# Last stage of a four-stage convolution kernel: the normalised state's fp16 halves go SBUF to SBUF to 64 rows instead of through DRAM to 128

**Profiler page.** How to read it: one execution, slowest core, us unless ns; L and a number is a source line. 1 busy time by engine, 2 the same in 40 slices (tenths; PEclk the granted TensorE clock), 3 DMA queues, 4 the chain that set the end, 5 groups by cost and what they waited for, 6 DMA issues and landing times.

```text
span 772.3 us, 53924 instructions
## 1 busy us (share of the span) xinstructions
PE 520.5 (67%) x24648; PEld 397.9 (52%) x24648; DVE 561.6 (73%) x691; ACT 486.5 (63%) x837; POOL 362.6 (47%) x556
## 2 busy tenths in 40 slices
PE   4556666244899989535656416268886878787798
PEld 4446565144788877335655302135554545454455
DVE  4799999897442432599999899556875757576677
ACT  4469999490121221339999583257886968686786
POOL 3398882013555520069885006245465354545331
PEclk9859889758899999858898859768998989899999
DMA  8949999200599999609999600177999999999994
GB/s 335 414 167 393 397 396 393 81 1 4 194 333 338 407 405 404 230 23 392 394 396 372 247 1 0 54 234 272 303 403 314 380 340 298 365 280 391 319 407 186
DMA packets 46083, 217.49 MB, mean 282 GB/s; under 512 B 7120, under 2 KB 18896, under 8 KB 25552
## 3 DMA queue, kind: packets, MB, share of 16 engines
q1 hardware_dynamic: 36576, 210.06, 73.4%
q10 hardware_dynamic: 9216, 6.30, 2.7%
q0 software_dynamic: 240, 0.53, 0.2%
HBM read 202.18 MB, written 8.39 MB: 273 GB/s over the span
## 4 chain that ended last, share of the span: by engine, by line
PE 31%; DMA 24%; DVE 16%; issue 10%; ACT 10%; POOL 5%; ACTq 2%; SPq 1%; DVEq 0%; POOLq 0%
PE psum L903 11%; DMA wring<-in_pairs 8%; PE psum L1016 5%; PE psum L990 5%; PE psum L927 4%; DMA wring<-in_w 4%; DMA beyond<-state_a 4%; ACT signs L519 4%; DMA split<-signs 4%; ACT state_b L651 3%; DVE xn_ring L265 2%; ACTq L535 2%; POOL xn_ring L265 2%; DVE state_a L811 2%; PE psum L913 2%
## 5 line engine op out<-in xcount | busy, mean ns | idle before, releaser
L866 DVE TENSOR_TENSOR state_b<-psum,state_b 128x512 f32<-128x512 f32 x256 | 167.9, 687 | 81.4 <-ACT state_b L651 79.2
L903 PE MATMUL psum<-signs,near 64*32 64x96 f16 (+3 forms) x6528 | 127.2, 219 | 98.5 <-DMA beyond<-nothing 38.6
L651 ACT ACTIVATE state_b<-psum 128x512 f32<-128x512 f32 x256 | 145.8, 596 | 41.1 <-PE psum L990 36.9
L903 PEld LDWEIGHTS psum<-signs,near 64*32 64x32 f16 (+1 forms) x6528 | 114.2, 104 | 107.4 <-issue 107.0
L751 DVE TENSOR_REDUCE abs_sums<-wring 128x1 f32<-128x2048 f32 x64 | 142.9, 2276 | 0.1
L519 ACT ACTIVATE signs<-wring 128x2304 f16<-128x2304 f32 x64 | 135.0, 2110 | 0.0
L990 PE MATMUL psum<-signs,sel 64*128 64x512 f16 x516 | 96.7, 414 | 31.8 <-ACT state_b L651 14.4
L1016 PE MATMUL psum<-state_b,wring 128*32 128x32 f32 x8192 | 107.3, 204 | 9.6 <-issue 5.7
L1016 PEld LDWEIGHTS psum<-state_b,wring 128*32 128x32 f32 x8192 | 90.1, 116 | 39.3 <-issue 25.5
L903 PE MATMUL psum<-wring,near 64*32 64x96 f32 (+5 forms) x3264 | 96.2, 240 | 16.9 <-DMA beyond<-nothing 10.6
L903 PEld LDWEIGHTS psum<-wring,near 64*32 64x32 f32 (+1 forms) x3264 | 86.8, 108 | 23.9 <-issue 23.9
(11 more groups left out here) (150 smaller groups left out, 878.7 us busy)
## 6 DMA issues: line engine op xcount, KB each, us to landing
wring<-in_w SPq DMA_DIRECT2D x96, 1152.0 KB, 11.1
wring<-in_pairs SPq DMA_DIRECT2D x64, 1152.0 KB, 9.4
wring<-split SPq DMA_DIRECT2D x28, 256.0 KB, 5.3
state_a<-in_x SPq DMA_DIRECT2D x8, 512.0 KB, 9.8
out<-state_a SPq DMA_DIRECT2D x32, 128.0 KB, 9.1
beyond<-state_b ACTq DMA_DIRECT2D x112, 32.0 KB, 6.0
split<-signs SPq DMA_DIRECT2D x7, 512.0 KB, 9.1
beyond<-state_a ACTq DMA_DIRECT2D x56, 32.0 KB, 5.8
```

What stands on the lines that cost most here:

```text
L651: act.activation(left[:, n % LSLOTS, :], psum[:, n % ASLOTS, :], ACT.Copy, scale=1.0 / HALF_SCALE / HALF_SCALE).then_inc(left_made, 1)
L866: dve.tensor_tensor(feats[:, n % FSLOTS, :], psum[:, ASLOTS + n % BSLOTS, :], left[:, n % LSLOTS, :], ALU.mult).then_inc(feats_made, 1)
L903: last = pe.matmul(psum[g * B:(g + 1) * B, bank, (a * C) % 512:(a * C) % 512 + (b - a) * C], acts[q, j, s, k, :], weights[q, j, kind, s, ( ...
```

**Old kernel.**

- time, median of 3 runs: 770.95 us (763.79 to 778.37)
- the profiled execution's own time: 774.13 us
- its span: 772.3 us
- last stage's steps in the span: from 505.3 us to the end
- PE, DVE, ACT, POOL busy over the span: 67%, 73%, 63%, 47%
- 665 to 699 us (eight steps): PE busy 26.54, DVE 23.32, ACT 25.82, POOL 15.96 us; DMA 325 GB/s
- DMA issues, median to landing: pairs 1152 KB 9.4 us; split out 512 KB 9.1 us; split back 256 KB x28 5.3 us; out 128 KB x32 9.1 us
- granted TensorE clock, 630 to 633 / 633 to 636 / 636 to 639 us: 0.50 / 0.72 / 1.00

**Computes.**

```python
def _L3_conv_ref(x, weight, idx_a, idx_b):      # all 496 pairs of positions of a row of 32
    cross = x[..., idx_a] * x[..., idx_b]
    feat = jnp.concatenate([x, x * x, cross], axis=-1)
    return jnp.einsum('bcij,cijo->bcio', feat, weight)
...
x = x + _L3_conv_ref(_gn(x), L3_conv_weight, L3_conv_idx_a, L3_conv_idx_b)
```

**Patch.** The DRAM tensor goes. Each part's halves are sent from hi_lo straight to rows 0 to 63 of `parts`, in eight transfers of 64 KB (of 32 KB each for the halves of the first part). GpSimd makes two copies of 64 rows for each step, one for each side, where it made one of 128 rows. The second part is sent behind a refill, after step 1. The passage of later parts is issued at once after step 7 of a part, in place of the write there and the read-back after the next step. The result is stored once for each part (512 KB) instead of once for each two steps (128 KB), the last part still by two steps.

```diff
-            def put_split(i):
-                sp.wait_ge(hi_split, i + 1)
-                sp.wait_ge(lo_split, i + 1)
-                sp.dma_start(split[i].rearrange("k p n -> p k n"), hi_lo[:, i % 2, :, :]).then_inc(split_out[i], 16)
-            def get_parts(i):
-                sp.wait_ge(split_out[i], 16)
-                if i >= 2:
-                    sp.wait_ge(ring_made, (i - 1) * KPART)
-                for side in range(2):
-                    for k in range(2):
-                        first = (2 * side + k) * W
-                        sp.dma_start(parts[first:first + W, i % 2, :, :],
-                                     split[i, k].rearrange("(g w) n -> w g n", g=G)).then_inc(parts_in[i], 16)
...
+            def spread_part(i, cols, made, landed):
+                for k in range(2):
+                    sp.wait_ge(made[k], 1 if i == 0 else i + 1)
+                    for g in range(G):
+                        sp.dma_start(parts[k * W:(k + 1) * W, i % 2, g, cols],
+                                     hi_lo[g * W:(g + 1) * W, i % 2, k, cols]).then_inc(landed, 16)
+            spread_part(0, slice(0, PHALF), (hi_half, lo_half), half_in)
+            spread_part(0, slice(PHALF, PART), (hi_split, lo_split), parts_in[0])
+            def put_result(k, steps):
+                sp.wait_ge(result_made, 2 + (k + steps) // HALF)
+                cols = slice(k * C4 * B, (k + steps) * C4 * B)
+                sp.dma_start(out[:, cols], state_a[:, cols]).then_inc(out_sem, 16)
             for k in range(NK):
                 sp.wait_ge(mixed, PT * (k + 1))
                 if k + WSLOTS < NK:
                     load_pairs(k + WSLOTS)
                 grp = k // GROUP
-                if k % (2 * GROUP) == 2 * GROUP - 1 and (grp + 3) // 2 < V:
-                    put_split((grp + 3) // 2)
-                if k % (2 * GROUP) == 0 and 2 <= grp // 2 + 1 < V:
-                    get_parts(grp // 2 + 1)
...
+                if k == 1:
+                    spread_part(1, slice(0, PART), (hi_split, lo_split), parts_in[1])
+                following = (grp + 3) // 2
+                if k % (2 * GROUP) == 2 * GROUP - 1 and following < V:
+                    sp.wait_ge(ring_made, 2 * KPART * (following - 1))
+                    spread_part(following, slice(0, PART), (hi_split, lo_split), parts_in[following])
+                if k % KPART == HALF - 1 and k > HALF:
+                    put_result(k // KPART * KPART - KPART, KPART)
+                if k % HALF == 1 and k > NK - KPART + HALF:
+                    put_result(k - 1 - HALF, HALF)
...
-                pool.tensor_copy(ring[:, k % GROUP, :].rearrange("p (g n) -> p g n", g=G),
-                                 parts[:, k // KPART % 2, :, k % KPART * C4 * B:(k % KPART + 1) * C4 * B]).then_inc(ring_made, 1)
+                for side in range(2):
+                    if side:
+                        pool.wait_ge(ring_made, 2 * k + 1)
+                    pool.tensor_copy(ring[side * 2 * W:(side + 1) * 2 * W, k % GROUP, :].rearrange("p (g n) -> p g n", g=G),
+                                     parts[0:2 * W, k // KPART % 2, :, k % KPART * C4 * B:(k % KPART + 1) * C4 * B]
+                                     ).then_inc(ring_made, 1)
+                pool.wait_ge(ring_made, 2 * k + 2)
```

More of the change, by code:

```diff
@@ L70, with build @@
 PHALF = PART // 2
-def build(nc, x, w_conv, bias, gamma_beta, w_pairs, mats, sel_rows, sel_index, split, out):
+def build(nc, x, w_conv, bias, gamma_beta, w_pairs, mats, sel_rows, sel_index, out):
     ctx = ExitStack()
@@ L190, in build @@
         squared = sem("squared")
-        half_out = sem("half_out")
         half_in = sem("half_in")
-        split_out = sems("split_out", V)
         parts_in = sems("parts_in", V)
@@ L332, in _ @@
[L332 to L344, removed]
@@ L345, in _ @@
-            put_split(1)
-            get_parts(1)
+            def spread_part(i, cols, made, landed):
[5 more added lines that the diff above has]
+            spread_part(0, slice(0, PHALF), (hi_half, lo_half), half_in)
@@ L352, in _ @@
                 grp = k // GROUP
-                if k % (2 * GROUP) == 2 * GROUP - 1 and (grp + 3) // 2 < V:
-                    put_split((grp + 3) // 2)
-                if k % (2 * GROUP) == 0 and 2 <= grp // 2 + 1 < V:
-                    get_parts(grp // 2 + 1)
[L357 to L365, removed]
+                if k == 1:
[8 more added lines that the diff above has]
+                    put_result(k - 1 - HALF, HALF)
+            put_result(NK - HALF, HALF)
+            sp.wait_ge(out_sem, 16 * (V - 1 + KPART // HALF))
         @block.gpsimd
@@ L436, in copy_ring @@
                 if k % (2 * GROUP) == 0 and k < NK:
-                    pool.wait_ge(parts_in[k // GROUP // 2] if k else half_in, 16 * 2 * 2)
+                    pool.wait_ge(parts_in[k // GROUP // 2] if k else half_in, 16 * 2 * G)
                 if k == GROUP:
-                    pool.wait_ge(parts_in[0], 16 * 2 * 2)
+                    pool.wait_ge(parts_in[0], 16 * 2 * G)
                 if k >= GROUP:
                     pool.wait_ge(gathered, (k - GROUP + 1) * PT)
-                pool.tensor_copy(ring[:, k % GROUP, :].rearrange("p (g n) -> p g n", g=G),
-                                 parts[:, k // KPART % 2, :, k % KPART * C4 * B:(k % KPART + 1) * C4 * B]).then_inc(ring_made, 1)
+                for side in range(2):
[5 more added lines that the diff above has]
+                pool.wait_ge(ring_made, 2 * k + 2)
             def copy_own(grp, half):
@@ L450, in copy_own @@
                 first = grp % 2 * GCOLS + half * HCOLS
-                pool.wait_ge(ring_made, grp * GROUP + HALF * (half + 1))
                 for g in range(G):
@@ L619, in high @@
                 if i >= 2:
-                    act.wait_ge(split_out[i - 2], 16)
+                    act.wait_ge(parts_in[i - 2], 16 * 2 * G)
                 act.activation(hi_lo[:, i % 2, 0, :], xn[:, i % 2, :], ACT.Copy, scale=HALF_SCALE).then_inc(hi_split, 1)
@@ L985, in gather @@
                 if t % PT == 0:
-                    pe.wait_ge(ring_made, j * GROUP + (t // PT + 1))
+                    pe.wait_ge(ring_made, j * (2 * GROUP) + 2 * (t // PT + 1))
                 for side in range(2):
@@ L1107 @@
          for k, v in arrays.items()}
-    split = nc.dram_tensor("split", (V, 2, P, PART), F16, kind="Internal").ap()
     out = nc.dram_tensor("out_0", (P, STATE), F32, kind="ExternalOutput").ap()
     build(nc, a["x"], [a["w0"], a["w1"], a["w2"]], [a["b0"], a["b2"]], a["gb"], a["pairs3"], a["mats"],
-          a["row"], a["index"], split, out)
+          a["row"], a["index"], out)
     r = run(nc, [{f"in_{k}": v for k, v in arrays.items()}], core_ids=[0])
```

**Predicted.** The prediction took weight stalls to slow the last stage and, once nearly gone, compute's 29 us per eight steps to bound it. Savings of 25 us in cycles and about 1.5 at the start: 771 - 26 = 745 us, range 734 to 761.

**Effect.** New time over old: 0.9771, so faster.

The changed kernel takes 751.53 us (748.79 to 753.75, 10 runs) against 771.45 us (763.79 to 778.95, 10 runs) for the kernel before: the ratio is 0.9771 (95% interval 0.9735 to 0.9807), faster by 2.3%. The interval reaches from 1.9 to 2.7%, so that it is faster is clear, and that it is so by over 2% is likely but not settled. A ratio leaves out runs over 1.5% above the fastest of their kernel, so it need not be the quotient of the medians beside it. The spans of the two profiled executions, 772.3 and 750.5 us, differ by 21.8 us.

A forecast was written before the change was run, and what follows sets the result against it.

The forecast's parts named there:

- The cycle: Last stage: eight steps, about 34 us with stalls, would take 29.2: 28.4 without a stall plus 0.8 for the split's work.
- The estimate that the queues would need a little less than the compute engines: Last stage, eight steps: weights 22 us, passage and store 5 more, 27 us in all, just under the compute's 29.
- The expectation on the clock: Last stage: with the stalls nearly gone, the cold clock behind each of them would go too; no separate size given.
- The hold: Last stage: SyncE's queue stood 37.8 us at the read-back, holding refills; DMA queues ran partly empty, share 0.58.
- The size of the gain: Last stage: five and a half eight-step cycles would save 4.5 us each, 25 us.
- The start: Last stage's start: the second passage of 2.58 us goes, GpSimd's first copies, 1.18 us, double; about 1.5 us saved.
- The counter-case: Last stage: doubled GpSimd copies, 0.59 us for each of 64 steps, come late and TensorE waits for the ring; 783 us.
- The milder case: Last stage: eight small transfers are slow and still hold refills, leaving half of the gain; 758 us.

**Why the prediction was right in its sum and wrong in its first reason.**

**Main cause.** In the kernel before, the time that the DMA queues needed set the pace of the last stage (98.5% busy from 541 to 733 us), and the split's trip through DRAM to 128 rows took the room that the weights needed. The copy of the halves for side b, 0.5 MB read back in each eight steps, is the largest single part that was tried: without that read-back, with the wait on SyncE's queue left as it was (33.7 us in six waits), the old kernel fell from 776.51 to 757.73 us (ratio 0.971, interval 0.962 to 0.980; the whole change has 0.977). In the traces six cycles of eight steps took 199.9 us in the kernel before, 185.5 without side b's read-back and 177.3 in the changed kernel, so that this part gives 14.4 of 22.6 us. Put back beside the changed kernel's own passage, a write and a read-back of 0.5 MB each took all of the gain away (777.21 us, where the kernel before took 776.51), though a short wait on SyncE's queue, 11.7 us in five waits, came with them.

The packets in the traces show it cycle by cycle. The table has the mean of four cycles, from the first matmuls of step 16 to those of step 48, and the time that the packets which start there took, divided by the 16 engines:

| kernel | cycle, us | all packets, us | weights | 2 KB packets of the halves | stores |
|---|---|---|---|---|---|
| before | 34.4 | 33.9 | 25.8 | 6.4 | 1.5 |
| before, read-back two steps later | 33.8 | 34.1 | 25.6 | 6.7 | 1.6 |
| before, without side b's read-back | 31.2 | 30.3 | 25.0 | 3.7 | 1.5 |
| changed | 29.8 | 28.5 | 24.9 | 2.1 | 1.3 |
| changed, hold alone put back | 30.9 | 29.9 | 25.8 | 2.6 | 1.3 |
| changed, write alone put back | 29.8 | 29.7 | 24.4 | 3.8 | 1.3 |
| changed, write and read-back put back | 34.1 | 34.3 | 26.3 | 6.4 | 1.3 |

While the packets need no more than the 29.8 us of the compute engines, the cycle is 29.8 us long, unless refills are held. Where they need more, the cycle follows them to within 0.9 us. Of the 5.4 us that the change takes off the packets' time, 4.3 are the halves'.

**The cycle.** The forecast was that eight steps, which took about 34 us, would take 29.2 without stalls, 28.4 of them from four undisturbed steps of 14.2 us and 0.8 for the split's work. Measured: 29.8 us in each of five cycles, with no stall for the weights. That step held, with the split's work 0.6 us too small. The estimate that the queues would need a little less than the compute engines held too, but with some luck: forecast were 22 us for the weights and 5 for passage and store, 27 in all, and the packets took 24.9 and 3.4, 28.5 with the rest. The expectation on the clock came true: the mean granted clock of the cycle rose from 0.90 to 1.00, and the same matmuls took 25.6 us in place of 27.7.

**The hold.** The first reason given was that SyncE's queue stood 37.8 us at the read-back and held the refills behind it, so that the DMA queues ran partly empty. This step failed as a cause. With the read-back issued two steps later the wait fell to 3.2 us and the time stayed (ratio 1.0009, interval 0.996 to 1.005), since there was next to no empty time to win: the share of 0.58 that the prediction pointed to was one stretch of 3 us, and over a cycle the queues' packets filled 33.9 of 34.4 us. The prediction's own prices would have said so: 22 us for the weights at 429 GB/s and 10 for the old kernel's 2 MB of halves and stores at 213 GB/s make 32 us, already over the compute engines' 29. The hold has a price once the queues have room: the same hold put into the changed kernel gave 758.31 us against 751.53, 6.8 us more (the two were timed apart). The changed kernel has neither, and lands at the compute engines' pace.

**Why so few bytes matter.** The prediction noted that a stretch with the read-back moved 213 GB/s where weights alone had 429, but read it as the hold's effect. It goes with the read-back's own packets: each of its transfers goes to 32 rows. Just after its issue at 652.20 us the queues are full and slow (stretches of 1 us of the kernel before; columns: us; PE, PEld, DVE, ACT and POOL busy; granted clock; DMA share; GB/s):

```profile
654.00:655.00 1.00, 1.00 (x62) 0.53 (x55) 1.00 (x2) 0.47 (x2) 0.79 (x2) 1.00 1.09 247
655.00:656.00 1.00, 0.79 (x66) 0.58 (x58) 0.67 (x2) 0.95 (x3) 0.79 (x2) 1.00 1.05 192
656.00:657.00 1.00, 0.59 (x4) 0.10 (x2) 0.63 (x2) 0.95 (x3) 0.00 (x0) 1.00 1.04 201
```

At a DMA share of 1.04 to 1.09, 192 to 247 GB/s move, about half of the 429 that weights alone reach. Nearly all of it is the read-back: of the 305 packets of 1 KB or more that start in these 3 us, 303 are its packets of 2 KB, and none is a store's. The size of the packets is not what makes them slow, as the write of the halves, from 128 rows, has 2 KB packets too. Over five parts the write's packets moved 386 GB/s for the time that they took, the read-back's 210. The changed kernel's SBUF-to-SBUF passage, 32 rows for each transfer, needed 2.1 us for 0.52 MB, 244 GB/s, so the slow rate goes with 32 rows with and without DRAM at the other end. A megabyte read back this way takes the queues' time of about 1.8 MB of weights (9.56 MB of them in 25.8 us). The Trainium skill, "SBUF — State Buffer", section "Door 1: The DMA port swizzle", says that transfer speed depends on how many of the 16 ports the rows reach, and by its formula 32 rows reach half of them; the halved rate agrees, but no run here reads the same bytes back to 128 rows in one transfer, so that the rows are the reason is not shown.

**The size of the gain.** Forecast was 25 us in five and a half cycles of 4.5 us. The prediction's own numbers, 34 less 29.2, would have made it 4.8 for each. The traces give 22.1 in six stretches, 4.1 to 5.1 in the middle four, as the first cycle (540.55 to 571.01 us) had been only 0.7 us longer before and the last stretch gave 3.1. A likely reason for the first, not tested, is that the weights' four slots were full at the stage's start and the queues were not yet in arrears. With the start, the terms were 26 us and measured were 19.9.

**The start.** Forecast was 1.5 us saved there; lost were 1.1 us at the first step (505.31 to 506.40) and 0.3 by 541 us. This step failed, and in all five kernels with the change: from GpSimd's last normalising instruction ahead of the stage (the first line of each list below) to the first step's matmuls they took 8.0 to 8.2 us, the three with the old passage 7.0 to 7.2. The second passage through DRAM did go, but it had hidden behind GpSimd, which was still normalising part 1. GpSimd at the start (start us, us, what), before and after:

```profile
498.30 2.34 POOL L478 TENSOR_TENSOR state_b<-state_b,stats 128x1024 f32<-128x1024 f32 x1
...
501.12 1.17 POOL L442 COPY signs<-wring 128x512 f16<-128x512 f16 x2 [0.48 <-DMA wring<-split]
...
502.72 2.26 POOL L456 COPY wring<-state_b 32x256 f32<-32x256 f32 x4 [0.43 <-POOL signs L442]
```

```profile
498.25 2.34 POOL L463 TENSOR_TENSOR state_b<-state_b,stats 128x1024 f32<-128x1024 f32 x1
...
500.54 3.61 POOL L426 COPY signs<-wring 64x512 f16<-64x512 f16 x4
...
504.21 1.76 POOL L441 COPY wring<-state_b 32x256 f32<-32x256 f32 x4
```

Only 0.48 us of waiting for the transfer was left to save, and four copies of 64 rows took 3.61 us where two of 128 took 1.17. Three of the four took 0.61 us each. The one that ran beside VectorE's split took 1.61.

**The counter-case.** That GpSimd's doubled copies would hold TensorE did not come: past the start no wait of TensorE on the ring is in the trace, and GpSimd is busy 21.6 of 29.8 us, as forecast (21). The milder case, small transfers that hold refills, did not come either: no refill came late. **The stores** gave nothing: with 128 KB stores put back the changed kernel took 749.21 us.

What stays open: how the 20 us divide between side b's read-back, the rest of the round trip and the hold. The intervals of the runs overlap, and the parts do not add, since each counts only while the packets' time is over the compute engines'. A packet's time also depends on its neighbours (the weights, nearly the same bytes in each row, took 24.4 to 26.3 us in the table), and no run tells apart whether that is room on the DMA engines or at the DRAM.

**What to carry to other kernels.**

When a stage's DMA share is near 1 and a wait on the issuing queue looks like the culprit, ask first what fills the queues, and sum the packets' time over one cycle beside the time of the engines: here an earlier issue bought nothing while the queues were full, and taking bytes away bought more than their share, as they moved in a slow form (transfers to 32 rows). A copy of data on chip by an engine with spare time can replace a second transfer of the same data, if its added time is off the path; at the start of a stage, check what else that engine has ahead of it. Effects of traffic are not additive: 0.5 MB more may cost nothing, and the next 0.5 MB everything.

**What the runs showed of the hardware that was not expected.**

- GpSimd's ring copy took a median of 607 ns on 64 rows and 610 ns on 128: half the rows saved nothing. It has 512 fp16 columns in both.
- In the changed kernel a ring copy ran beside each of VectorE's seven splits of a part. These seven copies took 1.48 to 1.61 us each, and from the second on the split took 1.63 to 1.67 us from start to end, where it took 1.21 in the kernel before. There a copy beside the first split took no longer than the rest, so what else is needed for it is open.
- Packets of 2 KB moved 386 GB/s from 128 rows to DRAM and 210 GB/s from DRAM to 32 rows for each transfer, in the same kernel (the one before).
- Issuing small transfers costs SyncE's queue time of its own. Eight SBUF-to-SBUF transfers of 64 KB, 32 rows each, took 4.99 us to issue (changed kernel, 633.48 us, 0.62 us for each); four read-backs of 256 KB took 1.76 us (0.44 each), and one write of 128 rows 0.38 us:

```profile
633.48 4.99 SPq L318 DMA_DIRECT2D wring<-signs  x8
```
